# Two rounds of cross-attention scores in flight per half, and new durations and weights in the planner

## What was changed

In the cross-attention each half gets two score buffers: round n uses buffer n % 2. The next round's scores are issued when the present scores have been copied out of the bank (layer 0) or reduced and shifted out of it (layers 1 and 2), so ahead of the present round's transposes, which go to the same bank and now wait for the next round's scores to have left it. The search of layer 0 replaces found values in the score buffer itself and no longer in a third one. In the planner, TensorE durations are changed, a table HOLD adds a weight to `behind` by engine, stage and layer, and SLACK and BEHIND have other values. No arithmetic is added or left out.

```diff
-        self.behind[key] = behind
+        layer = layer_of(args[0]) if args else 3
+        self.behind[key] = behind + HOLD.get((engine, stage, layer), 0.0)
...
-SLACK = 0.05
-BEHIND = [20.0, 0.0]
+HOLD = {
+    ("A", "ev_a", 0): 40, ("A", "ev_a", 1): -60, ("A", "ev_r", 1): -60, ("A", "ex", 1): -70, ("A", "exp", 2): -100,
...
+    ("V", "norm_a", 1): -30, ("V", "norm_r", 1): -35, ("V", "norm_r", 2): -80, ("V", "ox", 0): 30, ("V", "ox", 1): -95,
+    ("V", "res", 0): 30, ("V", "top_max", 0): 55, ("V", "v", 0): -40, ("V", "v", 1): 30, ("V", "vx", 0): 50,
+}
+SLACK = 0.2
+BEHIND = [10.0, 60.0]
...
-                p.add("CS", "PE", "tile", (i, n), 0.7 if L == 0 else 0.4, [release(at - 1)] + ([("S", "stack", i, g)] if u == 0 else []))
+                p.add("CS", "PE", "tile", (i, n), 0.65 if L == 0 else 0.4, [release(at - 1)] + ([("S", "stack", i, g)] if u == 0 else []))
...
-        p.add(ln, "PE", "query", (i, h), 1.75, [("A", "ev_r", i, 1, h)])
+        p.add(ln, "PE", "query", (i, h), 1.92, [("A", "ev_r", i, 1, h)])
...
+        scores(0)
         for n in range(4):
...
+            if n < 3:
+                scores(n + 1)
+            probabilities(n)
+            transposed(n)
...
-                p.add(ln, "PE", "down", (i, h, t), 3.4, [last])
+                p.add(ln, "PE", "down", (i, h, t), 3.62, [last])
...
-        score_sb = [hR_all[:, h, :, :].rearrange("p k t -> p (k t)") for h in range(2)]
-        rest_sb = [rest_all[:, h, :] for h in range(2)]
+        score_sb = [[hR_all[:, h, :, :].rearrange("p k t -> p (k t)"), rest_all[:, h, :]] for h in range(2)]
...
+        def p_turn(L, h, n):
+            return rest_all[:, h, :] if L > 0 and n % 2 else p_tm[h]
...
             # TensorE, scores(i, h, n), n > 0
-                    wait(px_ok[h], i, n)
+                    wait(sx_sb[h] if L == 0 else sx_max[h], i, n)
+                    wait(px_ok[h], i, n - 1)
...
             # TensorE, pT(i, h, n)
+                if n < 3:
+                    wait(sx_sb[h] if L == 0 else sx_max[h], i, n + 2)
+                else:
+                    wait(px_ok[h], i, n)
...
             # ScalarE, sc_ev(i, h, n)
-                wait(px_tm[h], i, n)
-                nc.scalar.copy(score_sb[h], bank[:, R + h, :]).then_inc(sx_sb[h].sem, 1)
+                wait(px_tm[h], i, n - 1)
+                nc.scalar.copy(score_sb[h][n % 2], bank[:, R + h, :]).then_inc(sx_sb[h].sem, 1)
...
             # VectorE, smax(i, h, m)
-                wait(pxT_ps[h], i, m)
+                wait(sx_max[h], i, m)
+                wait(pxT_ps[h], i, m - 1)
...
             # VectorE, the search of layer 0
+            def top_steps(h, m, step):
+                sc = score_sb[h][m % 2].rearrange("p (h s) -> p h s", h=8)
+                for e in range(8):
+                    if step % 2 == 0:
+                        i = V.max(top[:, h, e, step // 2, :], sc[:, e, :])
+                    else:
+                        i = V.match_replace(sc[:, e, :], top[:, h, e, step // 2, :], sc[:, e, :], -LARGE)
...
             def top_max(i, h, m):
                 wait(sx_sb[h], i, m + 1)
+                top_steps(h, m, 0)
                 wait(pxT_ps[h], i, m)
-                top_steps(h, (0,))
...
             def top_more(i, h, m, step):
-                top_steps(h, (step,))
+                if step == 1:
+                    wait(sx_max[h], i, m + 1)
+                top_steps(h, m, step)
```

## The computation

```python
# layer 0 (windows of 128 tokens, shift 64; 16 heads of 16)
x = x + _self_attn(_ln(x) * (1 + sc_msa) + sh_msa) * g_msa
x = x + _topk_cross_attn(_ln(x) * (1 + sc_mca) + sh_mca, context) * g_mca
x = x + _swiglu(_ln(x) * (1 + sc_mlp) + sh_mlp) * g_mlp      # hidden 1024
# in _topk_cross_attn:
scores = einsum('bqhd,bkhd->bhqk', q, k) / sqrt(D)            # 64 keys
top_s, top_i = jax.lax.top_k(scores, 16)
attn = softmax(top_s); o = sum of the 16 gathered v, weighted
# layers 1 and 2: full self-attention over 512 tokens, plain softmax
# cross-attention over the 64 context rows, GELU MLP of 1024
# layer 3: layer norm, attention to 64 prototypes, router over 3 experts
# (768 -> 512 -> 256, SiLU), a sigmoid gate, output projection, residual
```

## The kernel as it stood

| | |
|---|---|
| time, median of 3 runs | 2256.65 us (2254.84 to 2262.45) |
| profiled execution | 2235.25 us, span 2233.5 us |
| TensorE busy | 1881.2 us (84%) |
| VectorE busy | 1265.1 us (57%) |
| ScalarE busy | 775.1 us (35%) |
| GpSimd busy | 249.3 us (11%) |
| mean granted TensorE clock | 0.916 of full speed |

### One profiled run, no edit

How to read it: one execution, slowest core, us unless ns; L and a number is a source line. 1 busy time by engine, 2 the same in 40 slices (tenths; PEclk the granted TensorE clock), 3 DMA queues, 4 the chain that set the end, 5 groups by cost and what they waited for, 6 DMA issues and landing times. The chain is left out here.

```text
span 2233.5 us, 25582 instructions
## 1 busy us (share of the span) xinstructions
PE 1881.2 (84%) x9297; PEld 1137.7 (51%) x9297; DVE 1265.1 (57%) x3366; ACT 775.1 (35%) x1211; POOL 249.3 (11%) x395
## 2 busy tenths in 40 slices
PE   5367687778778789899999999999998869899988
PEld 5135465555534454454646454464645555555545
DVE  1047866976787847858585766768473521213122
ACT  0023333233234325545464544445454222212121
POOL 1012001111011002110111111020110010000000
PEclk9877798989989898999999999999999888999979
DMA  7654222204002104212130312414100010000000
GB/s 248 53 149 92 74 47 74 49 7 106 16 3 64 44 29 133 61 53 66 29 88 17 99 23 81 113 35 104 20 4 4 34 66 1 10 1 10 0 10 10
DMA packets 76277, 118.68 MB, mean 53 GB/s; under 512 B 15867, under 2 KB 35448, under 8 KB 75640
## 3 DMA queue, kind: packets, MB, share of 16 engines
q1 hardware_dynamic: 59073, 94.23, 17.2%
q10 hardware_dynamic: 17078, 22.82, 3.9%
HBM read 74.00 MB, written 39.87 MB: 51 GB/s over the span
## 5 line engine op out<-in xcount | busy, mean ns | idle before, releaser
L1413 ACT ACTIVATE probs<-bank 128x1024 f32<-128x1024 f32 x288 | 294.6, 1023 | 357.5 <-PE bank L1085 316.2
L1640 DVE TENSOR_REDUCE nm<-bank 128x2 f32<-128x1024 f32 x256 | 311.4, 1216 | 179.8 <-PE bank L1059 178.8
L1170 PE MATMUL bank<-hR_all,weights 128*128 128x256 f32 x1024 | 254.8, 398 | 36.5 <-DVE hid L1736 29.1
L1170 PEld LDWEIGHTS bank<-hR_all,weights 128*128 128x128 f32 x1024 | 193.6, 196 | 85.0 <-DVE hid L1736 39.9
L970 PE MATMUL bank<-weights,hid 128*128 128x256 f32 x832 | 190.8, 384 | 6.6 <-DVE xn L1807 4.4
L970 PEld LDWEIGHTS bank<-weights,hid 128*128 128x128 f32 x832 | 154.5, 190 | 36.5 <-issue 7.6
L1447 ACT ACTIVATE hid<-bank,vecs 128x256 f32<-128x256 f32 x192 | 84.0, 472 | 232.6 <-PE bank L1170 232.5
L1103 PE MATMUL bank<-probs,v_aug 128*32 128x512 f32 x1024 | 146.0, 644 | 21.5 <-ACT probs L1413 20.9
L1085 PE MATMUL bank<-q_stack,k_stack 64*128 64x512 f32 x512 | 130.4, 506 | 21.7 <-ACT probs L1413 16.6
L1807 DVE SCALAR_TENSOR_TENSOR xn<-bank,pr,xn 128x256 f32<-128x256 f32 x48 | 23.2, 484 | 195.9 <-PE bank L1312 195.1
L1059 PE MATMUL bank<-k_stack,q_stack 56*128 56x512 f32 x512 | 122.0, 472 | 14.4 <-DVE nm L1640 13.1
(11 more groups left out here) (236 smaller groups left out, 2943.5 us busy)
## 6 DMA issues: line engine op xcount, KB each, us to landing
q_stack<-q_scratch SPq DMA_DIRECT2D x96, 192.0 KB, 4.6
k_stack<-k_scratch SPq DMA_DIRECT2D x96, 192.0 KB, 5.0
q_scratch<-split SPq DMA_DIRECT2D x24, 512.0 KB, 2.7
k_scratch<-split SPq DMA_DIRECT2D x24, 512.0 KB, 2.9
q_scratch<-split SPq DMA_DIRECT2D x24, 256.0 KB, 3.0
k_scratch<-split SPq DMA_DIRECT2D x24, 256.0 KB, 3.2
gate_rows<-gate_scratch SPq DMA_DIRECT2D x28, 128.0 KB, 2.9
q_stack<-m_rows SPq DMA_DIRECT2D x96, 32.0 KB
```

Source lines behind the costliest of these rows:

```text
L1170: ins = mm(bank[:, R + h, e * HT:(e + 1) * HT], W[L]["m1"][:, k, m * P:(m + 1) * P], hR[h][:, k, :], start=(k == 0), stop=(k == KC - 1))
L1413: act(probs[:, 2 * pair:2 * pair + 2, :], bank[:, K:K + 2, :], ACT.Exp, scale=SCALE).then_inc(p_ok.sem, 1)
L1640: ins = V.tensor_reduce(nm[:, t, 4 * g + 2 * r:4 * g + 2 * r + 2], bank[:, S:S + 2, :], AX.X, ALU.max, negate=True)
```

## Forecast, written ahead of the run

Where the change acts, no single engine was taken to set the time; in layer 0 TensorE and VectorE wait for each other. 2256.65 - 20 - 5 - 10 - 10 = about 2212 us, 2168 to 2258 eight times in ten.

## Measured

Faster: a run takes 4.2% less time than it did.

The kernel with the change takes 2164.97 us (median of 4 runs, 2162.13 to 2167.34) against 2259.55 us (4 runs, 2254.84 to 2262.53): a ratio of 0.9583, with a 95% interval of 0.9559 to 0.9606. It is 4.2% faster, about 95 us, twice the 45 us that were forecast.

The account below looks back on a forecast made before the run.

Parts of the forecast that it names:

- The second buffer takes about 3 us off each of 24 rounds in layer 0, 72 us of latency: Layer 0, between searches: a product, four transposes and two copies leave the way in three of four rounds, 72 us.
- Most of those 72 us are hidden by the other half and the self-attention, so 20 us count: Layer 0: VectorE idled only 17.5 us before its search, TensorE 21.7 before the transposes, overlapping; so 20 us gained directly.
- No more than 5 us in layers 1 and 2, where TensorE is 94% busy: Layers 1 and 2, 900 to 1650 us: TensorE idles 45 of 750 us, waits mostly covered; at most 5 us gained.
- The order of the streams can fill 20 us: Planner's weights and durations fill idle time: 10 us in layer 0's MLP, 10 us after, mostly at 1650 to 1800.
- A stage placed too early could cost 24 us instead: In-order streams block behind an early stage: 12 passes, 2 us each, about 2280 us; slower by over 0.3%: chance 0.14.

Follow-up runs that it names:

- the first four experiments: Ratios to the kernel before: two score buffers with old planner 0.973; new planner settings with one buffer 1.0051; kernel after without weight table 0.9705, with weights negated 1.08.

## Looking back

### Why the prediction had the direction right and half the size

The main cause of the measured gain is the second score buffer. Alone, with the planner as before, it gave a ratio of 0.973 (0.9685 to 0.9775), two thirds of the 4.2%: 2.0 points when only layer 0 has it (ratio 0.98, 0.9747 to 0.9853), 1.1 points when only layers 1 and 2 do (ratio 0.9892, 0.9826 to 0.9957). The new settings of the planner are the smaller cause, 1.5 points, and only on top of the buffers; without its table of weights the kernel after loses 1.2 points. Below, a gain in microseconds is its ratio taken of the 2259.55 us of the kernel before.

- **The second buffer takes about 3 us off each of 24 rounds in layer 0, 72 us of latency.** Right in mechanism and size. With two buffers in layer 0 only, scores are copied ahead of the last round's probabilities, and the time from one copy of probabilities to the next fell from 18.3 to 15.1 us on average over the eight halves of the layer (four passes with two halves of 256 tokens each): 3.2 us, or 77 us in 24 rounds. In the first half, which has little other work beside it, it fell from 13.1 to 8.5 us.
- **Most of those 72 us are hidden by the other half and the self-attention, so 20 us count.** This is the step that failed: with the buffer in layer 0 only, 45 us came through (33 to 57 by the interval). The share was read from the wait just in front of the search, 17.5 us in 600, and the wait of TensorE before the transposes, 21.7 us. But those waits do not price the chain: in that same kernel the idle time in front of the search's steps fell from 18.2 to 4.8 us, while the transposes' wait grew to 33.7 us. And the other half's rounds cannot hide it, as the planner lets the second half's scores begin only after the first half's last probabilities. In the kernel before, the rounds of the eight halves lie end to end, 550 of 563 us; with two buffers in layer 0 they are through in 512 us. That this chain set the pace of layer 0 is read from the traces and was not tried by itself, and it does not give the time under another order: the kernel after fills 546 us with the same eight halves and is faster.
- **No more than 5 us in layers 1 and 2, where TensorE is 94% busy.** Wrong: 24 us with the buffers there alone, and at least 10 by the interval. From the first to the last value product (exponentials times values) of the self-attention in these layers the trace has 25.1 us less, 12.0 of it idle time of TensorE and 13.1 busy time for the same 5,178 matmuls or so. But such a stretch also moved by 7 to 11 us where no buffer was added, so the split is rough, and how the 24 us come about stays open. High busy share was read as a floor of work, and it was none.
- **The order of the streams can fill 20 us.** Too small, with the right sign: 1.5 points or 33 us for the weights, durations, SLACK and BEHIND on top of the buffers, and 1.2 points or 28 us of them by the table of weights (2194.5 us without it, ratio 0.9705, against 0.9583 with it). The new durations with SLACK and BEHIND, without the table, made no difference that can be told from zero. Half was expected in layer 0 and the rest mostly at the end of layer 2. In the traces all the settings together brought 4.9 us in layer 0 and 25.4 us in layers 1 and 2, and the table alone 13.0 and 17.5 us; the end of layer 2 took 126.8 us instead of 123.9. In layers 1 and 2, TensorE's idle time in front of the two groups that wait for the exponentials of the self-attention fell from 36.1 to 19.8 us.
- **A stage placed too early could cost 24 us instead.** It did not come about with the two buffers. An order can cost that and more: the same settings on the kernel with one buffer made it 0.5% slower (2272.94 against 2264.38 us), and all weights negated made the kernel after 8.0% slower than the kernel before (2441.68 against 2264.38 us). Which stages were too early there was not looked into.
- **A term that was missing: TensorE's clock.** The matmuls were taken as fixed work. Between the two traces their busy time fell by 19 of the 68 us, and the mean granted clock rose from 0.916 to 0.930. From 900 to 1650 us TensorE idled 97 us at a clock of 0.86 with negated weights, 48 us at 0.98 with the new settings and one buffer, 45 us at 0.97 before, and 33 us at 0.99 after: less idle time goes roughly with a higher clock. The two levels are 1.2 and 2.4 GHz; a scores product took between 592 and 1223 ns in the kernel before, and two of them took 2.08 us together at 209.5 us, where the granted clock was 0.50. The Trainium skill, TensorE: Matmul & The Clock Gate, section "Part 1: The HAM clock gate", says that throttled is the default state and activity releases it; the direction agrees with these traces. Whether the shorter gaps themselves raised the clock was not tried by itself.

A part of the 95 us is in no trace: the profiled execution of the kernel before was 24 us faster than its typical one, and what its slower executions spent the difference on was not seen in a trace. Their granted clock was lower: of 13 timed ones beside the first four experiments, the median has 0.905 against 0.916 of the profiled one; the slowest, 2272.16 us, had the lowest clock, 0.898, and the fastest, 2249.56 us, the highest, 0.919.

### What to carry to other kernels

Where a list scheduler interleaves several chains on engines that go through fixed streams, do not price a shorter chain by the wait at the line that it frees. Measure the chain's round, and look whether its copies run beside one another or end to end: here eight halves lay end to end in 550 of 563 us, and of some 77 us taken out of their rounds 45 us came off the time. A TensorE that is over 90% busy at a granted clock below 1 still has time to give, in its idle gaps and in matmuls that run at the lower clock. Tuned scheduler settings belong to one structure of the kernel: carried to the one-buffer kernel, these lost 0.5% where they gained 1.5 points on the other, so they are to be tuned after the structure.

### What the hardware showed that was not expected

The same 9297 matmuls were busy for 1881.2 us at a mean granted clock of 0.916, 1862.1 us at 0.930, and 1977.3 us at 0.862 (negated weights). The last two kernels differ only in the sign of the planner's weights, so the order of the same instructions moves TensorE's busy time by 115 us, 6%, with no matmul added. The figures with negated weights come from the page of the kernel with negated weights:

```profile
span 2436.4 us, 25758 instructions
...
PE 1977.3 (81%) x9297; PEld 1174.8 (48%) x9297; DVE 1265.6 (52%) x3366; ACT 779.4 (32%) x1213; POOL 250.2 (10%) x395
```
